# A selective scan with its step buffers shared: state input, state and product in one of nine buffers, GpSimd's inputs three steps ahead, first loads moved in the DMA queue

**Profiler page.** How to read it: one execution, slowest core, us unless ns; L and a number is a source line. 1 busy time by engine, 2 the same in 40 slices (tenths; PEclk the granted TensorE clock), 3 DMA queues, 4 the chain that set the end, 5 groups by cost and what they waited for, 6 DMA issues and landing times. The chain is left out here.

```text
span 14590.1 us, 88624 instructions
## 1 busy us (share of the span) xinstructions
PE 8678.6 (59%) x26672; PEld 2793.6 (19%) x26816; DVE 9257.5 (63%) x8214; ACT 4330.1 (30%) x4371; POOL 6262.8 (43%) x2937
## 2 busy tenths in 40 slices
PE   6474674746648466484664846648466384663846
PEld 1121221212212122121221312113122131221312
DVE  4756747567485674856748566575665756657566
ACT  2323233232322323223232232322323223232232
POOL 2715417154171541715417154261642716427164
PEclk8676766767667676676766767767676676766767
DMA  3505125051240512405124051340513405134051
GB/s 81 125 16 137 46 73 125 16 142 41 79 120 16 144 39 80 119 16 144 39 79 120 16 147 36 86 112 16 150 35 83 113 16 150 36 84 113 16 150 36
DMA packets 364229, 1164.38 MB, mean 80 GB/s; under 512 B 61487, under 2 KB 63039, under 8 KB 363599
## 3 DMA queue, kind: packets, MB, share of 16 engines
q1 hardware_dynamic: 358363, 1155.62, 31.0%
q10 hardware_dynamic: 3988, 1.01, 0.1%
q0 software_dynamic: 1248, 0.64, 0.0%
HBM read 959.86 MB, written 121.63 MB: 74 GB/s over the span
## 5 line engine op out<-in xcount | busy, mean ns | idle before, releaser
L796 PE MATMUL ps<-arena,sel_y 128*32 128x512 f32 x6144 | 2200.3, 882 | 4138.9 <-POOL arena L1037 4138.9
L1037 POOL TENSOR_TENSOR arena<-arena 128x1024 f32<-128x1024 f32 x1536 | 3798.8, 2474 | 635.2 <-DVE arena L986 597.6
L986 DVE TENSOR_TENSOR_SCAN arena<-ps,arena 128x1024 f32<-128x1024 f32 x1536 | 3514.6, 2290 | 717.2 <-POOL arena L1027 682.1
L902 ACT ACTIVATE ps<-arena,v_na 128x1024 f32<-128x1024 f32 x1536 | 1713.5, 1118 | 4085.7 <-DVE arena L986 3476.6
L796 PEld LDWEIGHTS ps<-arena,sel_y 128*32 128x32 f32 x6144 | 471.6, 150 | 5876.7 <-POOL arena L1037 3739.4
L617 DVE TENSOR_REDUCE arena<-ps 128x1 bf16<-128x1024 f32 x768 | 933.8, 1223 | 1015.6 <-PE ps L480 1015.0
L1027 POOL TENSOR_TENSOR arena<-arena 128x1024 f32<-128x1024 f32 x512 | 1201.3, 2346 | 468.7 <-DMA arena<-scan_dtu 468.7
L1019 POOL TENSOR_TENSOR arena<-arena,XN 128x1024 f32<-128x1024 f32 x32 | 75.2, 2350 | 2871.1 <-DVE arena L931 2871.1
L980 DVE TENSOR_TENSOR arena<-arena,ps 128x1024 f32<-128x1024 f32 x768 | 919.3, 1197 | 534.9 <-DMA arena<-scan_dtu 534.9
L597 ACT ACTIVATE arena<-ps 128x1024 f32<-128x1024 f32 x768 | 744.2, 1021 | 1056.4 <-PE ps L532 1056.4
L532 PE MATMUL ps<-arena 65*128 65x512 bf16 (+1 forms) x2928 | 759.3, 397 | 62.6 <-ACT arena L597 26.2
(11 more groups left out here) (213 smaller groups left out, 12246.7 us busy)
## 6 DMA issues: line engine op xcount, KB each, us to landing
arena<-scan_dt SPq DMA_DIRECT2D x768, 512.0 KB, 4.6
arena<-scan_dtu SPq DMA_DIRECT2D x768, 512.0 KB, 4.6
arena<-scan_bc SPq DMA_DIRECT2D x256, 512.0 KB, 6.3
arena<-arena SPq DMA_DIRECT2D x1152, 64.0 KB, 2.0
scan_dt<-arena SPq DMA_DIRECT2D x64, 512.0 KB, 9.8
scan_dtu<-arena SPq DMA_DIRECT2D x64, 512.0 KB, 7.6
scan_dt<-arena SPq DMA_DIRECT2D x64, 256.0 KB, 11.0
scan_dtu<-arena SPq DMA_DIRECT2D x64, 256.0 KB, 11.2
```

The costliest lines, as they stand in the source:

```text
L796: mm = nc.tensor.matmul(ps[3][32 * q:32 * q + 32, HALF * h:HALF * h + HALF], sel_y[:, r, :], hc[i % NHC][:, HALF * h:HALF * h + HALF], sta ...
L902: nc.scalar.activation(ps[1 + i % 2][:], dtr[:, i // 2 % RING, :], ACT.Exp, scale=v_na[:, at:at + 1]).then_inc(m_da, 1)
L986: nc.vector.tensor_tensor_scan(hs[:, i % 2, o], ps[1 + i % 2][:, o], bu[:, i % 2, o], 0.0, ALU.mult, ALU.add).then_inc(m_h, 1)
L1037: pool.tensor_tensor(hc[i % NHC], hs[:, i % 2, :], Cb[:, 2 * (k // 2) + f, :], ALU.mult).then_inc(m_hc, 1)
```

**Timings so far.**

| | us |
|---|---|
| median of 3 runs | 14572.99 |
| lowest and highest | 14550.2, 14592.92 |
| the profiled execution | 14591.93 |
| its span, first to last instruction | 14590.1 |
| busy in the span: TensorE, VectorE, ACT, GpSimd | 8678.6, 9257.5, 4330.1, 6262.8 |

**Reference program.**

```
dt = softplus(dt_proj(x_dbl) + bias)         # (K, D, L)
h_t[n] = h_{t-1}[n] * exp(dt_t * A[d, n]) + (dt_t * u_t) * B_t[n]
y_t    = sum_n h_t[n] * C_t[n]
```

**Modification.** The two buffers `bu`, the two `hs` and the six `hc` go. Nine buffers `step` take their place: six in `DT` and `DU` as before, three of their own. Input, state and product of step i all lie in `step[i % 9]`, the scan and the product being written over their input. So an input must now wait until the product of nine steps before is summed (`m_y`), on both engines; waits on the scans and products of two steps before go. GpSimd makes the input of step i+3, not i+1, ahead of the product of step i. SP issues the loads of the first six steps after the stores of source 0 and ahead of the stores of source 1.

```diff
-        bu = area([2, L])
-        hs = area([2, L])
+        more = area([3, L])
         YA = area([2, L])
-        hc = [DT[:, 0, :], DT[:, 1, :], DT[:, 2, :], DU[:, 0, :], DU[:, 1, :], DU[:, 2, :]]
+        step = [more[:, 0, :], more[:, 1, :], more[:, 2, :], DT[:, 0, :], DT[:, 1, :], DT[:, 2, :],
+                DU[:, 0, :], DU[:, 1, :], DU[:, 2, :]]
...
+        NBUF = len(step)
+        LEAD = 3
...
+                    if u == 2:
+                        sp.wait_ge(m_w[0], 8 * 16)
+                        for i in range(0, 2 * RING, 2):
+                            spread(i)
+            for i in range(2 * RING, NSTEP, 2):
...
             for i in range(NSTEP):
                 g, k, j, _, _, f = STEPS[i]
-                if i >= 2:
-                    dve.wait_ge(m_h, i - 1)
                 if not on_pool(i):
+                    if i >= NBUF:
+                        dve.wait_ge(m_y, (i - NBUF) // BATCH + 1)
                     dve.wait_ge(m_dul[i // 2 % RING], 16 * (i // 2 // RING + 1))
...
-                nc.vector.tensor_tensor_scan(hs[:, i % 2, o], ps[1 + i % 2][:, o], bu[:, i % 2, o], 0.0, ALU.mult,
-                                             ALU.add).then_inc(m_h, 1)
+                nc.vector.tensor_tensor_scan(step[i % NBUF][:, o], ps[1 + i % 2][:, o], step[i % NBUF][:, o], 0.0,
+                                             ALU.mult, ALU.add).then_inc(m_h, 1)
...
-                if i >= 2:
-                    pool.wait_ge(m_h, i - 1)
-                pool.tensor_tensor(bu[:, i % 2, :], dur[:, i // 2 % RING, :], Bb[:, 2 * (k // 2) + f, :], ALU.mult).then_inc(m_bup, 1)
+                if i >= NBUF:
+                    pool.wait_ge(m_y, (i - NBUF) // BATCH + 1)
+                pool.tensor_tensor(step[i % NBUF], dur[:, i // 2 % RING, :], Bb[:, 2 * (k // 2) + f, :], ALU.mult).then_inc(m_bup, 1)
 
             for i in range(NSTEP):
                 _, k, _, _, _, f = STEPS[i]
-                if i + 1 < NSTEP and on_pool(i + 1):
-                    state_input(i + 1)
+                if i == 0:
+                    for ahead in range(LEAD):
+                        if on_pool(ahead):
+                            state_input(ahead)
+                if i + LEAD < NSTEP and on_pool(i + LEAD):
+                    state_input(i + LEAD)
                 pool.wait_ge(m_cl_[k], 32)
                 pool.wait_ge(m_h, i + 1)
-                if i >= NHC:
-                    pool.wait_ge(m_y, (i - NHC) // BATCH + 1)
-                pool.tensor_tensor(hc[i % NHC], hs[:, i % 2, :], Cb[:, 2 * (k // 2) + f, :], ALU.mult).then_inc(m_hc, 1)
+                pool.tensor_tensor(step[i % NBUF], step[i % NBUF], Cb[:, 2 * (k // 2) + f, :], ALU.mult).then_inc(m_hc, 1)
```

More of the change, by code:

```diff
@@ L680, in build @@
         dur = area([RING, L])
-        bu = area([2, L])
-        hs = area([2, L])
+        more = area([3, L])
         YA = area([2, L])
-        hc = [DT[:, 0, :], DT[:, 1, :], DT[:, 2, :], DU[:, 0, :], DU[:, 1, :], DU[:, 2, :]]
-        RSTD = bu[:, 0, :]
+        step = [more[:, 0, :], more[:, 1, :], more[:, 2, :], DT[:, 0, :], DT[:, 1, :], DT[:, 2, :],
+                DU[:, 0, :], DU[:, 1, :], DU[:, 2, :]]
+        SQR = more[:, 0:2, :]
+        RSTD = more[:, 2, :]
         m_t = sem("scan_transposed_ready")
@@ L796, in scan_pe @@
                         mm = nc.tensor.matmul(ps[3][32 * q:32 * q + 32, HALF * h:HALF * h + HALF], sel_y[:, r, :],
-                                              hc[i % NHC][:, HALF * h:HALF * h + HALF], start=q not in fresh,
+                                              step[i % NBUF][:, HALF * h:HALF * h + HALF], start=q not in fresh,
                                               stop=not any(st[0] == g and st[3] == q for st in STEPS[i + 1:]))
@@ L800, in scan_pe @@
                 mm.then_inc(m_y, 1)
-            for src, ready, each, done, P in ((YA, m_ev, 0, m_mu, ps[0]), (hs, m_sq, 2, m_va, ps[1])):
+            for src, ready, each, done, P in ((YA, m_ev, 0, m_mu, ps[0]), (SQR, m_sq, 2, m_va, ps[1])):
                 for h in range(2):
@@ L827, in blocks_of, with spread @@
                         [16, 8, L])).then_inc(m_cl_[k], 16)
+            def spread(i):
+                _, k, j, _, _, _ = STEPS[i]
+                m = i // 2
+                if m >= RING:
+                    sp.wait_ge(m_da, i - 2 * RING + 2)
+                sp.dma_start(dtr[:, m % RING, :], dt_d[b, k, 16 * j:16 * j + 16, :].unsqueeze(1).to_broadcast(
+                    [16, 8, L])).then_inc(m_dtl[m % RING], 16)
+                if m >= RING:
+                    wait_inputs(sp, i - 2 * RING + 1)
+                sp.dma_start(dur[:, m % RING, :], du_d[b, k, 16 * j:16 * j + 16, :].unsqueeze(1).to_broadcast(
+                    [16, 8, L])).then_inc(m_dul[m % RING], 16)
             for s in range(2):
@@ L853, in scan_sp @@
                         blocks_of(0, 2)
-            for i in range(0, NSTEP, 2):
-                g, k, j, _, _, _ = STEPS[i]
-                s, m = g // 2, i // 2
+                    if u == 2:
[3 more added lines that the diff above has]
+            for i in range(2 * RING, NSTEP, 2):
                 if i == GROUP_END[1] + 1 - 8 + 2:
@@ L908, in scan_act @@
                     act.wait_ge(m_ce, 2 * h + c + 1)
-                    nc.scalar.activation(hs[0:m, c, halves[h]], YA[0:m, c, halves[h]], ACT.Square).then_inc(m_sq, 1)
+                    nc.scalar.activation(SQR[0:m, c, halves[h]], YA[0:m, c, halves[h]], ACT.Square).then_inc(m_sq, 1)
             for h in range(2):
@@ L979, in scan_dve @@
                         states = Bb[:, 2 * (k // 2) + 1, :]
-                    nc.vector.tensor_tensor(bu[:, i % 2, :], dur[:, i // 2 % RING, :], states, ALU.mult).then_inc(m_buv, 1)
+                    nc.vector.tensor_tensor(step[i % NBUF], dur[:, i // 2 % RING, :], states, ALU.mult).then_inc(m_buv, 1)
                 wait_input(dve, i)
                 dve.wait_ge(m_da, i + 1)
-                if i >= 2:
-                    dve.wait_ge(m_hc, i - 1)
                 o = slice(None, None, -1) if k >= 2 else slice(None)
-                nc.vector.tensor_tensor_scan(hs[:, i % 2, o], ps[1 + i % 2][:, o], bu[:, i % 2, o], 0.0, ALU.mult,
-                                             ALU.add).then_inc(m_h, 1)
+                nc.vector.tensor_tensor_scan(step[i % NBUF][:, o], ps[1 + i % 2][:, o], step[i % NBUF][:, o], 0.0,
+                                             ALU.mult, ALU.add).then_inc(m_h, 1)
                 for g_ in range(3):
```

15 lines of the change are left out of this document (3 added, 12 removed).

**After the run.** The kernel now needs 2.5% less time.

| | before | after |
|---|---|---|
| median of 4 runs | 14568.78 | 14201.49 |
| lowest and highest | 14550.2, 14592.92 | 14193.65, 14209.5 |
| span of the profiled execution | 14590.1 | 14204.1 |

After / before is **0.9747 (95% interval 0.973 to 0.9764)**: 2.5% faster. The forecast of 14270 is 68.5 us too high; the time lies in its range and in the forecast case's own range of 14190 to 14365. In the traces the spans differ by 386 us, 24.1 us a sample, where 19.2 were forecast.

The account below looks back on a forecast made before the run. GpSimd and VectorE wait on each other, GpSimd's chain the slower: 295.0 + 15 + 5.6 + 6.6 + 23.5 = 345.7 us against 358.9, started 6.0 earlier, saves 19.2 us a sample: 14270 us, range 14190 to 14365.

Parts of the forecast that it names:

- forecast case: Whole kernel: a gain of 13 to 24 us a sample, 14190 to 14365 us, chance 0.67.
- work: GpSimd in the scan loop: 128 instructions of 2.305 us, 295.0 us a sample.
- port: GpSimd instructions stretched by VectorE's SBUF-only inputs in the loop: 1.0 us x 15, 15 us a sample, bounds 12 and 19.
- waits for the sums: GpSimd inputs waiting for TensorE's batch of four products: 0.8 us x 7, 5.6 us a sample, bounds 0 and 14.
- start (in(3), in(7)): Loop's start: GpSimd's inputs of steps 3 and 7 wait 2.1 and 4.5 us for loads, 6.6 us.
- turns: Two turns to the second source, at steps 42 and 50: GpSimd idles 2 x 11.75 = 23.5 us a sample.
- waits for scans: GpSimd's products in the loop waiting for VectorE's scans: none in the sum, idle falling from 37 to under 5 us a sample.
- (a): Rival: sums and port bind harder in the loop, 14 + 19 in place of 5.6 + 15 us, 14464 us, chance 0.12.
- (b): Rival: GpSimd keeps the port, VectorE's SBUF input waits until GpSimd itself blocks; slower, 14832 us, chance 0.05.
- (c): Rival: the lead brings nothing, six steps stay at 21.2 us while the turns cost 7.8 us a sample; 14698 us, chance 0.03.
- (d): Rival: loss and gain cancel within 0.3%, pace gains only half or VectorE runs late after port waits; 14573 us, chance 0.05.
- (e): Rival: more than forecast, port waits hide in others and the sums cost 0; 14100 to 14180 us, chance 0.08.

Follow-up runs that it names:

- e5: Changed kernel with LEAD = 1 (GpSimd makes the input of step i+1, not i+3), nine buffers kept: 14452.2 us, 0.9913 of the kernel before.
- e1: Kernel before with only SP's new load order (first six steps' loads ahead of source 1's stores): 14426.8 us, 0.990 of the kernel before.
- e8: Changed kernel with VectorE's SBUF-only input reading B from PSUM instead (result wrong, only times of use): 14182.9 us, 0.9733 of the kernel before.
- e3: Changed kernel with SP issuing the new B and C rows at steps 46 and 56, not 42 and 50: 13869.6 us, 0.9515 of the kernel before.
- e2: Changed kernel with SP's old load order, first loads issued in the loop again: 14234.0 us, 0.9766 of the kernel before.

**Why the prediction was right, step by step.**

**The mechanism.** The prediction took the loop for a cycle of two engines and said that the lead opens it. e5 shows that: without the lead the cycle is back, with the same nine buffers (a loop of 357.9 us against 359.3 in e1, which has the same order of loads). Six steps take 19.48 us (19.3 to 20 forecast), and scans are waited for 1.8 us a sample (under 5 forecast).

**The terms of GpSimd's sum**, for the loop of a sample, in us:

| term | forecast | measured | from |
|---|---|---|---|
| work | 295.0 | 296.1 | GpSimd's busy time in e8's loop, where the port stretches nothing |
| port | 15 | 11.5 | e8 against the changed kernel |
| waits for the sums | 5.6 | 6.5 | 103.2 / 16 |
| start (in(3), in(7)) | 2.1 + 4.5 | 2.2 + 5.0 | means of the 16 samples |
| turns | 2 x 11.75 | 11.7 + 11.8 | means of the 16 samples |
| waits for scans | 0 | 1.8 | 29.4 / 16 |
| sum | 345.7 | 346.6 | |
| the loop | 345.7 | 346.9 | mean of 16 |

The sum comes so close because errors cancel, and that is luck. The port was 3.5 us too dear: I charged 15 of the 16 inputs a stretch of 1.0 us and let one lie in another wait, while four lie in waits that the change itself makes (the turns, the start, the sums) and 12 stretch an instruction. Against that, the waits for scans, which I put at nothing, are 1.8 us, the work 1.1, the sums 0.9 and the start 0.6 us more than forecast. In sum the loop is 1.2 us longer than forecast, and it starts 5.8 instead of 6.0 us earlier.

**The step that missed.** That the rest of the sample stays as it was stood behind "19.2 us a sample" without being said or priced. Attention is 5.3 us shorter and the stretch behind the loop 1.0: 6.1 us with the mixer's -0.2, 98 us in 16, which is more than the whole miss (68.5 us by the medians, 79 by the spans: 14204.1 + 1.8 us around the span, against 14285). Nothing in the changed lines could have told it; that attention's length has two values within the trace of before (240 and 248 us) could have, and would have widened the range downwards. I had written that the 16 samples before look alike; from one attention's start to the next they take 900.5 to 915.4 us. The mechanism of the forecast case stands; the term for the rest of the sample, put at nothing, was 6.1 us.

**The rivals.** (a), sums and port harder: the sums' waits are 6.5 us and not 14, the port is 11.5 and not 19. (b), GpSimd keeps the port: it does not. The longest of the 256 rows of VectorE's SBUF input in the timeline after is

```profile
7641.54 3.12 DVE L991 TENSOR_TENSOR arena<-arena 128x1024 f32<-128x1024 f32 x1
```

3.12 - 1.20 = 1.9 us of waiting, less than one GpSimd instruction of 2.35. The Trainium skill (SBUF — State Buffer, "Who interferes with whom") states that the pair is held for a whole instruction and that the other side blocks fully. The trace agrees from both sides: 2.34 us for an input of 1.20, which waited for the running product, and then one product of 2.35 us that took 1.0 us more. The prediction had also asked what it would be if GpSimd waited out the whole 1.20 us; it loses 1.0. (c) and (d) fall with the pace. (e) was not it either: the port was cheaper by 3.5 us, but the sums cost more than their price.

**What I said of the turns** was right in its price (23.5 forecast, 23.5 measured), and e3 shows the cause to be SP's order: 20.9 us of loop come back when the loads of two pairs of steps stand ahead of the first wait and those of three pairs ahead of the second. **Of the start**, "nearly all given back": 1.6 us of 5.8 are left by e2 against the changed kernel.

**What to carry to other kernels.**

In a program that an engine runs in order, an instruction moved forward takes everything behind it into its own wait. So when inputs are made earlier, look for each place where an input waits for a load, and move that load forward in the DMA queue by as much: here the change of the inputs without it gave 12 us a sample, and the load order gave 25 more. A lead or a ring has an optimum in the middle: one input ahead bound the chain, three bound the sums and the turns, two was best; try the neighbours before adding memory, since a tenth buffer only moved the wait to the next engine.

Compare two traces stage by stage, those with unchanged code too: here a stage that nobody touched differs by 8 us and more from sample to sample with the moment at which TensorE's clock rises, as much as a good edit is worth, and it hid 7 of the 9 us that e8 gained in its loop.

**What the runs showed of the hardware.**

- TensorE's granted clock rises from 1.2 to 2.4 GHz 61 to 63 or 79 to 82 us after the start of the same stage with the same instructions, and both happen within one execution (before: attention at 240 in 3 samples and 244 to 252 in 13; after: 240 in 14). In 210 samples of 14 traces the first goes with a stage of 239 to 241 us and the second with one of 247 to 252. What decides was not shown.
- Between back-to-back GpSimd instructions, a VectorE instruction with both operands in SBUF gets in when the running one ends: it took 2.34 us instead of 1.20, and GpSimd's following one lost 1.0 us. The kernel has 16 of them in a sample, of which 12 or 13 stretch a GpSimd instruction, and they cost GpSimd 11.5 us.
- Loads that did not need a product stood behind SP's wait for it, and GpSimd was idle for 11.7 and 11.8 us a sample; with the loads ahead of the wait the loop is 20.9 us shorter (e3).
